# First loads reordered, products of zeros ahead of the inputs, and the first tile scored twice before the second tile's keys

### What does this kernel compute?

```python
def _attn(q_in, k_in, v_in, wq, bq, wk, bk, wv, bv, wo, bo, causal):
    Q = (q_in @ wq + bq).reshape(Bq, Sq, H, HD)
    Kp = (k_in @ wk + bk).reshape(Bq, Sk, H, HD)
    V = (v_in @ wv + bv).reshape(Bq, Sk, H, HD)
    scores = jnp.einsum('bqhd,bkhd->bhqk', Q, Kp) / jnp.sqrt(jnp.float32(HD))
    if causal:
        scores = jnp.where(jnp.tril(jnp.ones((Sq, Sk), bool)), scores, -jnp.inf)
    a = jax.nn.softmax(scores, axis=-1)
    o = jnp.einsum('bhqk,bkhd->bqhd', a, V).reshape(Bq, Sq, Dm)
    return o @ wo + bo
...
x = _layernorm(x + _attn(x, x, x, ...), ln1_g, ln1_b)                          # stage 1, plain
x = _layernorm(x + _attn(x, encoder_output, encoder_output, ...), ln2_g, ln2_b) # stage 2
x = _layernorm(x + _moe(x, ...), ln3_g, ln3_b)                                 # stages 3 and 4
...
a = _attend(_heads(q), _heads(k), _heads(v), causal=True)                      # stage 9, plain
x = x + _lin(a, attn_proj_w, attn_proj_b)
```

### What was edited?

- The bias columns `cols` are loaded by ScalarE's queue, ahead of the key and query weights, instead of third in SyncE's queue.
- The broadcast rows are loaded in two parts: the first four ahead of the first output weights, the other eleven behind the last weights of the second stage. Two first-stage weights change places.
- Nine bf16 products of zeros are put on TensorE ahead of its wait for the identity. They wait for a memset of one third of a buffer, which is moved to the front of VectorE's program.
- The small tables that VectorE makes from `cols` are moved from ahead of the first key eviction into the fill near the end of the first stage; ScalarE and GpSimd wait for them later.
- In plain self attentions the second score tile comes ahead of k1 and q1, and the values (v, ve) come after the fourth score tile.

```diff
+FIRST_ROWS = 4
...
 SELF_ORDER = {
-    "plain": "k0 q0 k1 s0 mx0 q1 s1 mx1 ex0 ex1 v s2 mx2 ve tp0 s3 mx3 rs0 te0 ex2 | tp1 av0 te1 ex3 | tp2 av1 fin0 te2 rs1 |"
+    "plain": "k0 q0 s0 mx0 s1 mx1 k1 q1 ex0 s2 mx2 ex1 tp0 te0 s3 mx3 rs0 v ex2 ve | tp1 av0 te1 ex3 | tp2 av1 fin0 te2 rs1 |"
              " tp3 tro0 av2 te3 | av3 wh |",
...
-    out = attention_steps(L0SA, after=[("cols", None), ("tables", None)], fill=[k0[0], k0[1], v0[0]])
-    out += attention_steps(L0CA, gap=[v0[1][0], v0[2][0]], after=[v0[1][1], v0[2][1]], fill=[[] for _ in range(17)] + [[("bt", ROUTE)]])
+    out = attention_steps(L0SA, after=[("cols", None)], fill=[k0[0], k0[1], v0[0] + [("tables", None)]])
+    out += attention_steps(L0CA, gap=[v0[1][0], v0[2][0]], after=[v0[1][1], v0[2][1]], fill=[[] for _ in range(17)] + [[("bt", ROUTE), ("tabled", None)]])
...
                 sp.dma_start(x[:], t["x"]).then_inc(s["x_in"], 16)
                 sp.dma_start(ident[:], t["ident"]).then_inc(s["ident_in"], 16)
-                sp.dma_start(cols[:], t["cols"]).then_inc(s["cols_in"], 16)
...
                 load(sp, L0_ATTN[4])
+                sp.dma_start(rows[:, 0:FIRST_ROWS], t["rows"][0:FIRST_ROWS].rearrange("(o r) d -> o r d", o=1)
+                             .to_broadcast([T, FIRST_ROWS, D])).then_inc(s["rows_in"], 16)
+                load(sp, L0_ATTN[3])
                 load(sp, L0_ATTN[5])
-                sp.dma_start(rows[:], t["rows"].rearrange("(o r) d -> o r d", o=1).to_broadcast([T, NROW, D])
-                             ).then_inc(s["rows_in"], 16)
-                load(sp, L0_ATTN[3])
                 load(sp, L0_ATTN[6])
                 load(sp, L0_ATTN[7])
+                sp.dma_start(rows[:, FIRST_ROWS:NROW], t["rows"][FIRST_ROWS:NROW].rearrange("(o r) d -> o r d", o=1)
+                             .to_broadcast([T, NROW - FIRST_ROWS, D])).then_inc(s["late_rows_in"], 16)
...
             def _(pe):
+                pe.wait_ge(s["zeros_done"], 1)
+                for i in range(9):
+                    pe.matmul(TP[0][0:T, 0:4 * T], PTI[0:T, 0, 0:T], PTI[0:T, 0, 0:4 * T], start=True, stop=True)
                 pe.wait_ge(s["ident_in"], 16)
...
             def _(act):
 
+                act.dma_start(cols[:], t["cols"]).then_inc(s["cols_in"], 16)
                 for name in (L0_ATTN[1], L0_ATTN[0]):
                     load(act, name)
...
+                dve.memset(PT[:, 0, :], 0.0).then_inc(s["zeros_done"], 1)
                 dve.memset(neghalf[:], -0.5)
...
-                dve.memset(PT[:], 0.0).then_inc(s["pad_done"], 1)
+                dve.memset(PT[:, 1:NT, :], 0.0).then_inc(s["pad_done"], 1)
```

More of the change, by code:

```diff
@@ L458, in network @@
         s = {n: sem(n) for n in [
-            "ident_in", "cols_in", "half_in", "x_in", "ctx_in", "ctok_in", "rows_in", "route_in", "tables_done", "rows_done", "pad_done",
+            "ident_in", "cols_in", "half_in", "x_in", "ctx_in", "ctok_in", "rows_in", "late_rows_in", "zeros_done", "route_in", "tables_done", "rows_done", "pad_done",
             "ring_full", "xb_done", "pool_chain", "dve_chain", "act_chain", "stat_done", "rstd_done", "xn_done", "ctok_normed",
@@ L877, in _ @@
                                        ).then_inc(ring_mark(key), 1)
-                    elif kind == "tables":
+                    elif kind == "tabled":
                         act.wait_ge(s["tables_done"], 1)
@@ L1048, in _ @@
                         pool.wait_ge(s["xn_done"], plan.normed["ln", L.name] + 1)
+                        if L is ROUTE:
+                            pool.wait_ge(s["late_rows_in"], 16)
                         link(pool.tensor_tensor(xb[:], xn[:], row(L.pre[0]), ALU.mult))
@@ L1139, in _ @@
                         if L is L0LN:
-                            dve.wait_ge(s["rows_in"], 16)
+                            dve.wait_ge(s["late_rows_in"], 16)
                             dve.wait_ge(s["stat_done"], i + 1)
```

### Where does the old version spend its time?

One profiled execution on the slowest core, in us unless ns is written; L12 is line 12 of the kernel. 1 busy time (PEld: TensorE's weight loads), 2 busy tenths in 40 slices (PEclk: granted clock), 3 DMA queues, 4 the chain that ended last, 5 costly groups with the idle time before them and its releaser, 6 DMA issues.

```text
span 272.5 us, 5482 instructions; the slowest of 8 cores (270.1 to 272.5 us)
## 1 busy us (share of the span) xinstructions
PE 235.1 (86%) x1921; PEld 190.1 (70%) x1921; DVE 177.9 (65%) x447; ACT 153.6 (56%) x430; POOL 29.9 (11%) x70
## 2 busy tenths in 40 slices
PE   2897899889999999974896997899978788899885
PEld 2666568759999999752673876787866555668664
DVE  2555489855889988668668894424563654689620
ACT  2273178836677788458734995436280290379622
POOL 0002200014001000012113440100000100100010
PEclk9999999979999999998678699999999995999999
DMA  6999999979299999999200000000000000000000
GB/s 135 271 223 316 283 253 310 295 247 282 86 278 277 296 295 325 316 298 313 95 2 1 2 2 0 0 0 4 0 2 0 0 4 0 0 2 4 1 2 17
DMA packets 23035, 35.70 MB, mean 131 GB/s; under 512 B 1960, under 2 KB 19568, under 8 KB 22384
## 3 DMA queue, kind: packets, MB, share of 16 engines
q1 hardware_dynamic: 22464, 34.82, 43.2%
q10 hardware_dynamic: 544, 0.52, 0.9%
HBM read 35.23 MB, written 0.11 MB: 130 GB/s over the span
## 4 chain that ended last, share of the span: by engine, by line
PE 54%; DVE 16%; ACT 12%; issue 11%; POOL 4%; DMA 2%; SPq 0%; POOLq 0%; ACTq 0%; DVEq 0%
PE ring L650 7%; ACT P L957 7%; PE attn_out L838 6%; PE turned L736 5%; PE ring L827 5%; PE ring L795 4%; PE ring L709 4%; PE ring L818 3%; PE attn_out L802 3%; PE attn_out L772 2%; DVE P_turned L1310 2%; PE ring L717 2%; DMA cols<-in_cols_dram 2%; PE turned L626 2%; PE ring L664 2%
## 5 line engine op out<-in xcount | busy, mean ns | idle before, releaser
L957 ACT ACTIVATE P<-ring,negm 112x112 f32<-112x112 f32 (+1 forms) x80 | 34.7, 448 | 22.9 <-DVE negm L1283 22.5
L736 PEld LDWEIGHTS turned<-ident,P 112*125 112x125 f32 (+1 forms) x208 | 29.7, 181 | 14.4 <-DVE P_turned L1310 6.5
L736 PE MATMUL turned<-ident,P 112*125 112x112 f32 (+1 forms) x208 | 36.3, 290 | 2.8 <-DVE P_turned L1310 1.8
L1283 DVE TENSOR_REDUCE negm<-ring 112x1 f32<-112x375 f32 (+1 forms) x44 | 24.4, 561 | 10.7 <-PE ring L717 6.7
L1310 DVE TENSOR_TENSOR P_turned<-turned,P_turned 125x336 f16<-125x336 f32 (+1 forms) x44 | 23.4, 532 | 5.1 <-ACT P_turned L978 4.4
L1062 POOL TENSOR_TENSOR nrm<-mv,neghalf 112x1 f32<-112x1 f32 x11 | 6.4, 581 | 176.2 <-DVE mv L1136 176.2
L978 ACT ACTIVATE P_turned<-turned 125x336 f16<-125x336 f32 (+1 forms) x44 | 20.9, 477 | 1.5 <-PE turned L736 1.4
L957 ACT ACTIVATE P<-ring,negm,dmul 112x112 f32<-112x112 f32 (+1 forms) x32 | 17.5, 557 | 6.9 <-POOL negm L1070 6.7
L709 PE MATMUL ring<-keys_context_plain,keys_self 128*112 128x375 f16 x96 | 20.0, 328 | 1.4 <-DVE keys_self L1229 1.4
L876 ACT ACTIVATE hT<-ring,cols 128x112 f32<-128x112 f32 x6 | 2.7, 443 | 31.9 <-PE ring L637 31.9
L626 PE MATMUL turned<-causal,ident 112*112 112x448 bf16 x71 | 18.1, 380 | 0.0
(11 more groups left out here) (201 smaller groups left out, 531.9 us busy)
## 6 DMA issues: line engine op xcount, KB each, us to landing
late_w<-in_L_xattn_e_w_dram SPq DMA_DIRECT2D x12, 1024.0 KB, 13.4
ff_w<-in_L_xattn_e_w_dram SPq DMA_DIRECT2D x2, 1024.0 KB, 15.7
attn_w<-in_L_xattn_e_w_dram SPq DMA_DIRECT2D x2, 1024.0 KB, 9.3
late_w<-in_L_xattn_wkv_dram SPq DMA_DIRECT2D x1, 2048.0 KB, 14.0
ff_w<-in_L_xattn_ff_w_dram SPq DMA_DIRECT2D x1, 2048.0 KB, 14.6
rows<-in_rows_dram SPq DMA_DIRECT2D x1, 1680.0 KB, 15.0
ff_w<-in_L_xattn_ff_w_dram SPq DMA_DIRECT2D x1, 1024.0 KB, 18.0
attn_w<-in_L_xattn_wq_dram SPq DMA_DIRECT2D x1, 1024.0 KB, 15.3
```

The source lines that it names most:

```text
L736: last = pe.transpose(TP[j % 2][0:w, i * T:(i + 1) * T], P[0:T, j % NP, i * w:(i + 1) * w], ident[0:T, 0:T])
L957: last = act.activation(P[0:T, j % NP, cs], frm[0:T, cs], ACT.Exp, bias=negm[:, j % 4, i:i + 1], scale=scale, accum_out=sums[:, parity(L), ...
L1283: dve.tensor_reduce(negm[:, j % 4, 0:L.per], src, AX.X, ALU.max, negate=True).then_inc(s["max_done"], 1)
```

### What were the times without the change?

| | before |
|---|---|
| median of 3 runs | 275.35 us |
| profiled execution, its own time | 274.39 us |
| its span on the slowest core | 272.5 us |
| TensorE busy | 235.1 us (86%) |
| VectorE busy | 177.9 us (65%) |
| ScalarE busy | 153.6 us (56%) |
| GpSimd busy | 29.9 us (11%) |
| chain that ended last: TensorE / VectorE / ScalarE / DMA | 54% / 16% / 12% / 2% |

### Did it help?

The edit cost 2.6% of the run time.

The kernel became slower: 282.2 us (median of 6 runs, 281.25 to 282.99) against 274.91 us (median of 6), a ratio of 1.0261 with a 95% interval of 1.0234 to 1.0288. That is 7.3 us.

What follows compares the result with a forecast made beforehand. The kernel was taken to wait at the start for inputs, then in stages 1 and 9 on ScalarE's exponentials. First stage -1.9 us plus ninth +1.5 us gave -0.4 us, so 274.9 us; range 273.4 to 276.7.

Steps and rivals of the forecast that it cites:

- Both terms of the sum: First stage: a gain of about 1.9 us; ninth stage: a loss of 1.5 us from the new order; together -0.4 us.
- The start would gain: First stage: key eviction near 6.3 instead of 8.07, bounded by the key weights; exponentials about 2.6 us earlier.
- Products of zeros would bring TensorE to its full pace: Start of first stage: score tiles at the later pace, 0.92 instead of 1.70 us; first scores end another 0.8 us sooner.
- The tables, put off, cost 0.7 us late in the first stage: Late first stage: the small tables return on VectorE between the last steps and take back 0.7 us.
- The new order's loss in the first stage is already within the start's gain: First stage: ScalarE running dry for about 1.5 us counted as already within the 1.9 us gain, so not added.
- The new order costs 1.5 us in the ninth stage: Ninth stage: second key eviction behind two maxima, third scores near 219.9 instead of 218.85, ScalarE dry for about 1.5 us.
- The strongest way to the other side: First stage: idle between zeros and scores returns TensorE to its early pace, almost no gain, 276.6 us; chance of slower 0.32.

### Why was the prediction wrong?

The main cause: the new order moves the projection and eviction of the second key tile (heads 8 to 15) behind the scores and maxima of the first tile's heads. The new order alone, on the kernel before, took 281.02 us against 275.45; with only those keys put back ahead of the scores it took 276.27. So 4.75 us of the 7.3 us hang on this one place. Everything else in the change, with the old order, cost 1.5 us (276.99 against 275.45).

Both terms of the sum failed: the start with its loads, zeros and tables was to gain 1.9 us and cost 1.5, and the order was to cost 1.5 us and cost 5.6.

- *The start would gain: the biases come early, the first keys are evicted 1.8 us sooner and the exponentials start 2.6 us sooner.* Wrong in its sign. The keys were evicted 1.15 us sooner on the slowest core (6.92 against 8.07) and 0.5 us in the median of the eight; what bounded them was not the key weights, which landed at about 4.7 us, but the key products, which ended at 6.80. The scores need the queries too, and their weights, behind the biases in the same queue, landed at 8.97 instead of about 6.4. The exponentials started 1.34 us later (13.54 against 12.20). I had bounded the start by the key weights and not asked what else shares the queue. With the biases alone moved back, the query weights took 5.2 us from issue to landing again instead of 7.3, and the first scores began some 2 us sooner on the slowest core, 1.3 us in the median. Whether the biases ahead in the queue, or the other queue starting its large loads earlier, made them late was not separated.
- *Products of zeros would bring TensorE to its full pace.* On six of eight cores they did not: the four key products right behind them took 1.16 to 1.20 us. On the other two these took 0.67 us, but then TensorE stood idle, waiting for the query weights, and the granted clock fell to 0.50. The first score tile took 1.70 us on all eight cores with the zeros and without, and in the two runs without them the time was within the changed kernel's spread.
- *The tables, put off, cost 0.7 us late in the first stage.* They ran on VectorE from 26.18 to 26.89 us, ahead of the last steps of that stage, as expected. No run moved them alone.
- *The new order's loss in the first stage is already within the start's gain.* It was put at nothing without a reason: the gain of 1.9 us is 2.6 us less 0.7 us for the tables, and neither is the order's. With the new order alone the sum with the residual, which closes the first stage, began 2.8 us later than before (27.9 against 25.1 us, medians of the eight cores); with the second keys put back ahead of the scores it began at 26.5 us.
- *The new order costs 1.5 us in the ninth stage, because the second tile's keys wait behind two maxima.* The wait was there and was not sized too small: where the clock held, the stage grew by 0.5 to 1.2 us, and the third scores began 0.8 us later. What was missing is the clock. Where it did not hold, the stage grew from 19.2 to 22.0 us, and the slowest core sets the time. The idle time of TensorE had no term in the sum. But the second keys' products had filled that wait; without them TensorE was idle for 0.49 us, the granted clock fell to 0.56, and a score tile took 1.70 instead of 0.92 us. With useless products in this wait and in the one ahead of the third scores, and nothing else changed in the order, the clock stayed at 1.00 there, no core took over 20.39 us for the stage, and the time went from 1.0212 of the kernel before to 1.0125 of it (281.02 and 277.81 us).
- *The strongest way to the other side, 276.6 us: TensorE falls back to its early pace in the first stage.* This happened on two cores; on the other six TensorE had not left that pace. It was only part in any case: the first stage did not just lose its gain, it lost 3.7 us by its end on the slowest core (the sum with the residual began at 30.36 instead of 26.63 us) and 4.8 us in the median of the eight (29.9 against 25.1). That is about the 2.8 us of the order alone and the 2.1 us of all the rest with the old order. Behind it, on the slowest core, the eight context products that took 1.89 us before took 3.56 us, at a granted clock of 0.52 to 0.63. This is not new with the change: before it they took 2.4 to 3.6 us on five of the eight cores, though not on the slowest. After it they took 2.9 to 3.6 us on all eight. How much of that spread is due to the order and how much to the loads is open.

The range, 273.4 to 276.7 us, was too narrow for a sum of two terms with opposite signs, each of them resting on an untested bound.

### What carries over to other kernels?

Before moving work away from the front of a wait, ask which idle time it was filling, and on which engine; on TensorE that filler also held the clock on most cores. A cost that was named for two stages must stand in the sum twice. A load that is put first in a queue delays the ones behind it: look for the last of all inputs that the first dependent step needs, not for the one that was late before. With eight cores the time is that of the slowest, so a fall of the clock on one core in eight is paid in full.

### What did the runs show of the hardware?

- With the same program the granted clock fell in the ninth stage on some cores and not on others: in one execution the stage took 22.0 us on four cores and 19.7 to 20.4 us on the other four. Under the new order alone it was one of eight, and with the second keys put back ahead of the scores still one of eight, with a stage of 20.7 us.
- At the start of the changed kernel the granted clock reads 1.00 on the slowest core from 11 to 13 us while score tiles take 1.70 us instead of 0.92; on core 1 the same tiles take the same time and it reads 0.50 from 10 to 14 us. There the pace must be read from the durations.
- Nine products of zeros, 3.6 us long, ahead of the inputs brought the four key products behind them to full pace on 5 of 24 cores in three kernels (0.67 to 0.70 us); in the five kernels without them it was none of 40 (1.16 to 1.19 us).
- 67 KB of biases ahead of two 256 KB weights, with the other queue moved up, made the second of them land 2.6 us later on the slowest core (8.97 against 6.4 us), and at 7.7 to 9.0 instead of 6.1 to 6.6 us over the eight. The page "DMA: Bandwidth & Descriptors" of the Trainium skill, section "Issuing engines are not separate DMA queues", says that DMAs from different engines run on the same 16 DMA engines and interleave; by that rule a second queue is no lane of its own, and the trace agrees: from 4 to 7 us after the change, while the query weights were under way (7.3 us from issue to landing), both queues moved data, 0.25 MB through ScalarE's and 0.22 MB through SyncE's.
